# One product of every attention block: from VectorE to GpSimd

## The chip, the cores and the metric

The program runs on the 8 NeuronCores of one Trainium2 chip. Every core runs the same instructions on its own data: core 2b and core 2b+1 share batch element b, and each owns 2048 of its 4096 tokens. The cores do not exchange anything. The metric is the device time of the slowest core, in microseconds (us). The engines of a core are TensorE (PE in the profile, with its weight loads as PEld), VectorE (DVE), ScalarE (ACT), GpSimd (POOL) and SyncE (SP, which here only issues DMAs). Each engine executes its own list of instructions strictly in order, and waits for others by semaphores.

## The reference

One transformer layer in float32: a layer norm, attention with 16 heads of 64 dimensions and rotary positions, a second norm inside the attention part, a residual sum, a third norm, and a feed-forward part with an exact gelu.

```python
q = _apply_rope(q, cos, sin)
k = _apply_rope(k, cos, sin)
scores = jnp.einsum('bhqd,bhkd->bhqk', q, k) / jnp.sqrt(jnp.float32(D))
w = jax.nn.softmax(scores, axis=-1)
attn = jnp.einsum('bhqk,bhkd->bhqd', w, v)
...
x = x + _L0_attn_ref(_layernorm(x, axis=-1), ...)
x = x + _L0_ffn_ref(_layernorm(x, axis=-1), ...)
```

The change is in the division that the softmax needs: the kernel sums exponentials times v without dividing, and divides the finished sums of a block by the sum of its exponentials.

## The kernel before, in words

**Blocks and steps.** Attention runs as 32 blocks. A block is one pair of heads and 512 queries, and has 32 steps, one for 128 keys each; there are 1024 steps. In a step TensorE makes the scores (L999), ScalarE takes the exponential of 128x1024 of them into a ring of eight buffers (L1177), and TensorE multiplies a few steps later with v (L1026). The v matrix has a column of ones, so that row 64 of the accumulators in PSUM is the sum of the exponentials. All engines walk through one list of events (`SCHED`), which `schedule()` writes out by hand: every event has a place n on a step, and each engine picks the kinds of event that are its own.

**The end of a block.** For block j the list has seven events of kind "B", k = 0 to 6. The place of k = 1 to 6 is counted in steps after the block's last step (`END_LAGS`: 8, 14, 15, 19, 29 and 31, and for the last block of each query group 8, 11, 12, 15, 22, 24).
- k = 0: VectorE copies the accumulators (65x1024) from PSUM to `pvc` (L1413) and signals `pvf`. TensorE may not begin the sums of the next block before that. The copy itself waits for `ao` of the block before, since it overwrites `pvc`.
- k = 1: SP moves row 64 to `den8` (L794). k = 2: VectorE takes the reciprocals (L1418). k = 3 and 4: SP writes them to memory and reads them back, spread over 64 partitions, into `recb` (L804); the broadcast signals `rb`.
- k = 5: the product `ao_t = pvc[0:64] * recb[0:64]` (L1423, 64x1024, two float32 tiles in SBUF to a bfloat16 tile). It waits for `rb` and for `as` (the store of the block before, which reads `ao_t`), and signals `ao`.
- k = 6: SP stores the two heads (L811) after `ao`, and signals `as`.

**What else GpSimd does.** It squares and adds rotated queries and keys (L650, L651, L656, events "K"; TensorE sums them at L972 and VectorE takes a maximum at L1389). It issues casting weight loads (L560, L568, events "C", each held until the score step of its place has been made), loads of normalised tokens (L547, held by `item`) and of the second weight matrix (L632). For each of 16 groups of 128 tokens ("O" items) it loads x (L577) and makes three tiles from it (L588, L592, L593, events "XA"), which VectorE needs for the second norm.

**What else VectorE does.** It evacuates the items that TensorE makes between the steps (rotation L1225 to L1240, v at L1376, feed-forward sums at L1334), and the second and third norm of the O groups (L1249 to L1281, with L1268 and L1273 reading two SBUF tiles each). ScalarE makes the two deviations of a norm (L1146) in line with its exponentials, so a late moment of VectorE holds up the exponentials.

Of the kernel before, what the change touches and what calls it, by code (L numbers as in the profile page):

```python
# [10 lines left out]
ALU = mybir.AluOpType  # L11
# [292 lines left out]
def build_nc():  # L304
# [35 lines left out]
    sb = Sems(nc, st)  # L340
# [40 lines left out]
    with (  # L381
# [42 lines left out]
        q_t, ao_t, pvc = qao[:, 0:1024], qao[0:64, 1024:2048], pvcb[0:65, :]  # L424
# [81 lines left out]
        def whole(i, k):  # L506
            return k == 9 or k == (1 if i < ENDS[0] else 5)
# [18 lines left out]
        def _(gpsimd):  # L526
# [71 lines left out]
            for kind, i, k in SCHED:  # L598
                if kind == "S":
                    step = i + 1  # L600
                if kind == "C":
                    gpsimd.wait_ge(sb.h("scr"), step)
                    cast_weights(i)
                if kind == "W0":
                    gpsimd.wait_ge(sb.h("scr"), step)
                    if i == 0:
                        gpsimd.wait_ge(sb.h("item"), NBASE)
                        gpsimd.wait_ge(sb.h("evac"), NBASE)
                        gpsimd.wait_ge(sb.h("nsq"), len(ITS))
                        for par in range(2):  # L610
                            gpsimd.wait_ge(sb.h("kq%d" % par), 128 * len(ITS) // 2)
                        gpsimd.wait_ge(sb.h("pv"), PV_COUNT[8 * KC - 1])
                        gpsimd.wait_ge(sb.h("wc0"), 64)
                    if i < 4:
                        gpsimd.dma_start(
                            wo_t[:, i * 2048:(i + 1) * 2048],
                            wob_s[:, i * 2048:(i + 1) * 2048]).then_inc(sb.h("wol"), 16)
                    else:
                        src, dst = ((bo_d, bo_t), (gam_d, gam_t[:, :]), (bet_d, bet_t[:, :]))[i - 4]
                        gpsimd.dma_start(dst, src).then_inc(sb.h("vec"), 16)  # L620
                if kind == "X":
                    load_x(i)
                if kind == "XA":
                    add_x(i)
                if kind == "W2":
                    j = BLOCKS.index((2 + i, 3))
                    gpsimd.wait_ge(sb.h("scr"), min(step, NSTEP))
                    if i == 0 and k == 0:
                        gpsimd.wait_ge(sb.h("wc2"), 512)
                    if k == 0:  # L630
                        gpsimd.wait_ge(sb.h("pv"), PV_COUNT[KC * (j + 1) - 1])
                    gpsimd.dma_start(  # L632
                        w2_at(8 * i + k), w2b_s[:, (8 * i + k) * 1024:(8 * i + k + 1) * 1024],
                    ).then_inc(sb.h("w2l"), 16)
                if kind == "K":
                    it = i
                    e = stg[:, (it % 2) * 1024:(it % 2) * 1024 + 512]
                    o = stg[:, (it % 2) * 1024 + 512:(it % 2) * 1024 + 1024]
                    if it in GROUP_ITS[0][:-1]:
                        gpsimd.wait_ge(sb.h("evac"), R_ITEM[it] + 1)  # L640
                        if it >= 2:
                            gpsimd.wait_ge(sb.h("kq%d" % (it % 2)), 128 * (it // 2))
                            gpsimd.wait_ge(sb.h("sqb"), it - 1)
                        gpsimd.tensor_sub(e, rope_t[:, 0:512], rope_t[:, 1024:1536])
                        gpsimd.tensor_add(o, rope_t[:, 512:1024], rope_t[:, 1536:2048],
                                          ).then_inc(sb.h("rope"), 1)
                    gpsimd.wait_ge(sb.h("rope"), it + 1)
                    if it >= 1:
                        gpsimd.wait_ge(sb.h("sqs"), it)
                    gpsimd.tensor_mul(sq_t[:, 0:512], e, e).then_inc(sb.h("sqa"), 1)  # L650
                    gpsimd.tensor_mul(sq_t[:, 512:1024], o, o).then_inc(sb.h("sqb"), 1)  # L651
                    gpsimd.wait_ge(sb.h("sqa"), it + 1)
                    gpsimd.wait_ge(sb.h("sqb"), it + 1)
                    if it >= 2:
                        gpsimd.wait_ge(sb.h("nsq"), it - 1)
                    gpsimd.tensor_add(  # L656
                        sq_s[:, (it % 2) * 512:(it % 2) * 512 + 512],
                        sq_t[:, 0:512], sq_t[:, 512:1024]).then_inc(sb.h("sqs"), 1)
                if kind != "I" or not whole(i, k):
                    continue  # L660
                what, ld, arg = ITEMS[i]
                if i >= NBASE:
                    continue
                if i == LOAD_END[5]:
                    load_wkq(1)
                for later in range(8, len(LOADS)):
                    if i == LOAD_END[LN_BEFORE[later]]:
                        load_tokens(later)
                if i == LOAD_END[6]:
                    load_wv(1)  # L670
                if i == LOAD_END[9]:
                    load_wkq(2)
                if i == LOAD_END[17]:
                    load_wkq(3)
# [537 lines left out]
        def _(vector):  # L1212
# [72 lines left out]
            for kind, i, k in SCHED:  # L1285
# [116 lines left out]
                elif kind == "N":  # L1402
                    vector.wait_ge(sb.h("nm"), i + 1)
                    vector.tensor_reduce(  # L1404
                        negB_t[:, 2 * i:2 * i + 2],
                        ps[:, 3072:3076].rearrange("p (a b) -> p a b", b=2),
                        axis=AX.X, op=ALU.min).then_inc(sb.h("guard"), 1)
                elif kind == "B" and k == 0:
                    vector.wait_ge(sb.h("pv"), PV_COUNT[KC * (i + 1) - 1])
                    if i >= 1:  # L1410
                        vector.wait_ge(sb.h("ao"), i)
                        vector.wait_ge(sb.h("d8"), 16 * i)
                    vector.tensor_copy(pvc, ps[0:65, 2048:3072]).then_inc(sb.h("pvf"), 1)  # L1413
                elif kind == "B" and k == 2:
                    vector.wait_ge(sb.h("d8"), 16 * (i + 1))
                    if i >= 1:
                        vector.wait_ge(sb.h("rd"), 16 * i)
                    vector.reciprocal(rec8[:, :], den8[:, :]).then_inc(sb.h("r8"), 1)  # L1418
                elif kind == "B" and k == 5:
                    vector.wait_ge(sb.h("rb"), 16 * (i + 1))  # L1420
                    if i >= 1:
                        vector.wait_ge(sb.h("as"), 32 * i)
                    vector.tensor_tensor(ao_t, pvc[0:64, :], recb[0:64, :],  # L1423
                                         ALU.mult).then_inc(sb.h("ao"), 1)


            def results(p):
# [112 lines left out]
```

## Time and profile before

| what | value |
|---|---|
| three runs, the slowest core | 1682.03, 1718.99 and 1891.7 us, median 1718.99 |
| the profiled execution, its own time | 1681.61 us |
| its span on the slowest core (core 3) | 1680.0 us (the eight cores: 1663.6 to 1680.0) |
| busy share of the span | PE 93%, ACT 75%, DVE 39%, POOL 26% |
| mean granted TensorE clock of the cores | 0.989 to 0.993 of full speed |
| projections and norms only | 0 to about 165 us |
| attention, with projections between its steps | about 165 to 665 us |
| attention, with O and feed-forward items between its steps | about 665 to 1340 us |
| rest of the feed-forward part | about 1340 to 1680 us |

The busy shares are means over stages that have different limits. Whether an operation costs anything is read from who waits for it in its stage. In a timeline an entry in brackets is the idle time of the engine ahead of that instruction and what ended it; an instruction without one followed on the one before it on that engine. A duration can include time in which the instruction had been started but was held.

### The profile page before, as it was taken

What the parts mean: (1) busy time and instruction counts of PE and PEld (TensorE: products, weight loads), DVE (VectorE), ACT (ScalarE), POOL (GpSimd) and SP (SyncE); (2) the same over time, 40 slices, a digit from 0 to 9 for tenths busy, and PEclk for the clock granted to TensorE, in tenths of its full rate; (3) what the DMA queues carried; (4) which work ended last, traced back from release to release, by engine and by line L of the source; (5) the groups of instructions that cost most, each with busy time, mean ns of one, the idle gap of its engine ahead of it and who ended that gap; (6) DMA issues with size and microseconds to landing.
All of it is one profiled execution on the core that took longest, in us unless ns stands there. A gap on an engine that the chain in (4) does not pass through costs nothing.

```text
span 1680.0 us, 35900 instructions; the slowest of 8 cores (1663.6 to 1680.0 us)
## 1 busy us (share of the span) xinstructions
PE 1560.5 (93%) x11876; PEld 782.3 (47%) x11876; DVE 650.3 (39%) x913; ACT 1266.4 (75%) x1288; POOL 432.1 (26%) x420
## 2 busy tenths in 40 slices
PE   2998999799999999878999998999999978999997
PEld 1443555355555554333445544555455433444443
DVE  3895576344443675000632453222731213410001
ACT  3563999699999999999999988999999923340210
POOL 0654334243311333003302321002424021032101
PEclk9999999999999999999999999999999989999999
DMA  9978655879723343324357753445476487593512
GB/s 231 301 204 199 181 152 146 142 122 152 139 88 97 104 139 104 94 55 101 88 143 178 182 155 123 130 144 171 147 211 214 142 273 238 179 298 124 163 38 75
DMA packets 140556, 259.10 MB, mean 154 GB/s; under 512 B 41824, under 2 KB 84960, under 8 KB 136288
## 3 DMA queue, kind: packets, MB, share of 16 engines
q1 hardware_dynamic: 97472, 168.70, 33.4%
q0 software_dynamic: 42912, 88.09, 23.3%
q8 instruction: 109, 1.79, 0.4%
q14 instruction: 63, 0.52, 0.1%
HBM read 214.52 MB, written 77.73 MB: 174 GB/s over the span
## 4 chain that ended last, share of the span: by engine, by line
PE 67%; ACT 12%; DMA 9%; issue 5%; DVE 5%; SPq 1%; ACTq 0%; POOL 0%; DVEq 0%; POOLq 0%
PE ps L1026 22%; PE ps L959 20%; PE ps L999 10%; ACT ring L1177 10%; PE ps L1052 7%; PE ps L1096 3%; DMA wbuf<-wv 2%; DMA k_fm<-pre_s 2%; DMA csn<-pre_s 2%; PE ps L949 2%; DMA wbuf<-w1b_s 1%; PE ps L943 1%; DMA qao<-q_s 1%; DMA den<-pvcb 1%; SPq L777 1%
## 5 line engine op out<-in xcount | busy, mean ns | idle before, releaser
L1177 ACT ACTIVATE ring<-ps,negB_t 128x1024 bf16<-128x1024 f32 x1024 | 1096.2, 1116 | 79.4 <-PE ps L999 62.4
L1026 PE MATMUL ps<-ring,v_tm 64*65 64x512 bf16 x4096 | 624.1, 379 | 1.1 <-ACT ring L1177 0.5
L999 PE MATMUL ps<-qao,k_fm 64*128 64x512 bf16 x2048 | 413.5, 379 | 44.2 <-ACT ring L1177 40.9
L1026 PEld LDWEIGHTS ps<-ring,v_tm 64*65 64x65 bf16 x4096 | 245.4, 107 | 220.6 <-issue 93.7
L999 PEld LDWEIGHTS ps<-qao,k_fm 64*128 64x128 bf16 x2048 | 125.2, 94 | 177.0 <-issue 109.9
L959 PE MATMUL ps<-k_fm,wbuf 64*128 64x512 bf16 x1376 | 197.9, 378 | 0.0
L1334 DVE COPY csn<-ps 128x1024 f32<-128x1024 f32 x48 | 58.8, 1224 | 266.0 <-PE ps L959 246.8
L650 POOL TENSOR_TENSOR sq_t<-stg 128x512 bf16<-128x512 bf16 x48 | 56.7, 1182 | 241.4 <-DVE stg L1240 238.3
L959 PEld LDWEIGHTS ps<-k_fm,wbuf 64*128 64x128 bf16 x1376 | 80.3, 94 | 68.3 <-issue 33.7
L1432 DVE TENSOR_TENSOR pvcb<-ps,pvcb 128x1024 f32<-128x1024 f32 x8 | 9.8, 1222 | 212.6 <-PE ps L1052 191.8
L1225 DVE TENSOR_SCALAR rope_t<-ps,bkq_s 128x512 f32<-128x512 f32 x36 | 27.2, 755 | 137.6 <-PE ps L959 137.6
L1413 DVE COPY pvcb<-ps 65x1024 f32<-65x1024 f32 x32 | 39.1, 1221 | 105.1 <-PE ps L1026 105.1
L959 PE MATMUL ps<-k_fm,lnT 64*128 64x512 bf16 x512 | 73.6, 376 | 0.0
L568 POOL DMA_DIRECT2D w2b_s<-w x32 | 17.0, 530 | 194.6 <-PE ps L999 194.6
L959 PE MATMUL ps<-lnT,k_fm 64*128 64x512 bf16 x384 | 56.1, 384 | 9.4 <-DVE v_tm L1376 7.9
L949 PE MATMUL ps<-wbuf,lnT 128*128 128x512 bf16 x256 | 59.6, 379 | 0.7 <-DMA wbuf<-wv 0.7
L1376 DVE TENSOR_TENSOR v_tm<-ps,bvb_s 128x512 bf16<-128x512 f32 x64 | 41.3, 688 | 48.1 <-PE ps L959 41.4
L656 POOL TENSOR_TENSOR sq_s<-sq_t 128x512 bf16<-128x512 bf16 x48 | 55.4, 1153 | 10.0 <-POOL sq_t L651 8.3
L959 PE MATMUL ps<-lnT,wbuf 64*128 64x512 bf16 x384 | 55.0, 376 | 0.3 <-DVE negB_t L1404 0.3
L1207 ACT ACTIVATE k_fm<-ps,b_pt_s 128x512 bf16<-128x512 f32 x8 | 5.1, 684 | 62.6 <-PE ps L1096 62.6
L895 PE MATMUL ps<-ident_b,ring 128*128 128x128 bf16 x256 | 21.4, 232 | 32.7 <-ACT ring L1122 19.7
L1112 ACT COPY lnT<-ps 128x1024 bf16<-128x1024 bf16 x32 | 32.2, 1007 | 24.5 <-PE ps L895 24.4
(166 smaller groups left out, 1795.3 us busy)
## 6 DMA issues: line engine op xcount, KB each, us to landing
wbuf<-w1b_s SPq DMA_DIRECT2D x56, 512.0 KB, 5.3
pre_s<-csn SPq DMA_DIRECT2D x48, 512.0 KB, 5.3
lnT<-ln_s POOLq DMA_DIRECT2D x20, 1024.0 KB, 6.6
k_fm<-pre_s SPq DMA_DIRECT2D x27, 512.0 KB, 6.7
k_fm<-x SPq DMA_DIRECT2D x24, 512.0 KB, 10.5
csn<-pre_s SPq DMA_DIRECT2D x21, 512.0 KB, 7.1
csn<-csk SPq DMA_DIRECT2D x32, 256.0 KB, 3.8
csn<-snk SPq DMA_DIRECT2D x32, 256.0 KB, 4.4
```

Of the source, the lines that this page charges most:

```text
L650: gpsimd.tensor_mul(sq_t[:, 0:512], e, e).then_inc(sb.h("sqa"), 1)
L656: gpsimd.tensor_add(sq_s[:, (it % 2) * 512:(it % 2) * 512 + 512], sq_t[:, 0:512], sq_t[:, 512:1024]).then_inc(sb.h("sqs"), 1)
L949: last = tensor.matmul(banks(i)[k], lhs, rhs, start=(dc == 0), stop=(dc == NDC - 1))
L959: last = tensor.matmul(banks(i)[y], lhs, rhs, start=(dc == 0 and k == 0), stop=(dc == NDC - 1 and k == 5), tile_position=(half.start, 0))
L999: last = tensor.matmul(ps[:, b:b + 512], k_fm[half, p * S + kc * 128:p * S + kc * 128 + 128], q_t[half, (j % 2) * 512:(j % 2) * 512 + 512] ...
L1026: last = tensor.matmul(pv_b[hh][0:65, :], v_tm[half, v0:v0 + 65], ring[half, r0:r0 + 512], start=(kc == 0 and k == 0), stop=(kc == KC - 1 ...
L1052: last = tensor.matmul(ps[:, b:b + 512], h1_at(q, hc)[:, tok:tok + 128], w2_at(hc)[:, h * 512:(h + 1) * 512], start=(hc == 0), stop=(hc == ...
L1096: last = tensor.matmul(ps[:, b:b + 512], lhs, rhs, start=(dc == 0), stop=(dc == NDC - 1))
L1177: scalar.activation(ring[:, (n % RING) * 1024:(n % RING) * 1024 + 1024], ps[:, b:b + 1024], AF.Exp, bias=negB_t[:, p:p + 1], scale=0.125). ...
L1334: vector.tensor_copy(csn[:, (arg % 2) * 1024:(arg % 2) * 1024 + 1024], pair(i),).then_inc(sb.h("evac"), 1)
L1376: last = vector.tensor_add(v_r[:, 4 * vv:4 * vv + 4, kc + y, :].rearrange("p pr (h u) -> p pr h u", u=65)[:, :, :, 0:64], b.rearrange("p ( ...
L1413: vector.tensor_copy(pvc, ps[0:65, 2048:3072]).then_inc(sb.h("pvf"), 1)
```

## The change

The product of k = 5 leaves VectorE's walk through the list and enters GpSimd's. Its operands, its waits and its signal are the same.

```diff
@@ the walk of GpSimd (between "C"/"W0" loads and "X", "XA", "W2", "K")
+                if kind == "B" and k == 5:
+                    gpsimd.wait_ge(sb.h("rb"), 16 * (i + 1))
+                    if i >= 1:
+                        gpsimd.wait_ge(sb.h("as"), 32 * i)
+                    gpsimd.tensor_tensor(ao_t, pvc[0:64, :], recb[0:64, :],
+                                         ALU.mult).then_inc(sb.h("ao"), 1)
@@ the walk of VectorE
-                elif kind == "B" and k == 5:
-                    vector.wait_ge(sb.h("rb"), 16 * (i + 1))
-                    if i >= 1:
-                        vector.wait_ge(sb.h("as"), 32 * i)
-                    vector.tensor_tensor(ao_t, pvc[0:64, :], recb[0:64, :],
-                                         ALU.mult).then_inc(sb.h("ao"), 1)
```

Lines of GpSimd's walk from L624 on stand six lines lower in the changed kernel (L650 becomes L656, L632 becomes L638); the new product is L625.

GpSimd's list in the middle of the projections, around the product of block 3 (squares and sum of one rotated item, a casting load of w1, a token load, a load of projection weights), before:

```order
129 L650 TENSOR_TENSOR sq_t<-stg 128x512
130 L651 TENSOR_TENSOR sq_t<-stg 128x512
131 L656 TENSOR_TENSOR sq_s<-sq_t 128x512
132 L560 DMA w1b_s<-w1 128x4x256
133 L547 DMA lnT<-ln1_s 128x4096
134 L528 DMA wbuf<-wkq 128x8x512
```

and after the change:

```order
132 L656 TENSOR_TENSOR sq_t<-stg 128x512
133 L657 TENSOR_TENSOR sq_t<-stg 128x512
134 L662 TENSOR_TENSOR sq_s<-sq_t 128x512
135 L560 DMA w1b_s<-w1 128x4x256
136 L625 TENSOR_TENSOR qao<-pvcb,recb 64x1024
137 L547 DMA lnT<-ln1_s 128x4096
138 L528 DMA wbuf<-wkq 128x8x512
```

The product stands behind the squares, their sum and one casting load. On VectorE it stood directly behind the rotation that the squares wait for.

GpSimd's list around the products of blocks 21 to 25, after the change; before, the same rows stood there without the L625 rows:

```order
290 L568 DMA w2b_s<-w2 128x1024 x2
291 L625 TENSOR_TENSOR qao<-pvcb,recb 64x1024
292 L568 DMA w2b_s<-w2 128x1024
293 L625 TENSOR_TENSOR qao<-pvcb,recb 64x1024 x3
294 L577 DMA v_tm<-x 128x1024
295 L625 TENSOR_TENSOR qao<-pvcb,recb 64x1024
296 L588 TENSOR_SCALAR stg<-v_tm,rstd1,nb1 128x1024
297 L592 TENSOR_TENSOR stg<-stg,v_tm 128x1024
298 L593 TENSOR_TENSOR v_tm<-v_tm,bet_s 128x1024
299 L577 DMA v_tm<-x 128x1024
```

The load of x for one O group and its three tiles now stand behind the products of four blocks, where nothing in GpSimd's list held them back before.

GpSimd's list around the product of block 28, after the change (L638 are loads of the second weight matrix, L588 to L593 the tiles of O group 13):

```order
330 L588 TENSOR_SCALAR rope_t<-v_tm,rstd1,nb1 128x1024
331 L592 TENSOR_TENSOR rope_t<-rope_t,v_tm 128x1024
332 L593 TENSOR_TENSOR v_tm<-v_tm,bet_s 128x1024
333 L638 DMA v_tm<-w2b_s 128x1024 x2
334 L625 TENSOR_TENSOR qao<-pvcb,recb 64x1024
335 L638 DMA v_tm<-w2b_s 128x1024
```

Here the product comes behind the three tiles of an O group and two loads; on VectorE nothing of these stood ahead of it.

## Rows read from the trace of the kernel before

**Rows 1.** Groups by line, engine, shape: busy us, mean ns; idle before it.

```profile
L1423 DVE TENSOR_TENSOR qao<-pvcb,recb 64x1024 bf16<-64x1024 f32 x32 | 40.9, 1278 | 24.5 <-DMA recb<-rec_s 24.5
...
L592 POOL TENSOR_TENSOR rope_t<-rope_t,v_tm 128x1024 f32<-128x1024 f32 x10 | 24.3, 2425 | 1.5
...
L644 POOL TENSOR_TENSOR stg<-rope_t 128x512 bf16<-128x512 f32 x11 | 14.0, 1268 | 73.9 <-DVE rope_t L1361 68.0 <-DMA q_s<-stg 3.7 <-DMA k_fm<-stg 2.2
```

**Rows 2.** Waits of PE, 196 to 1350 us: total us, times, longest.

```profile
PE ps L959 <- DVE v_tm L1376: 7.9, 1, 7.9
```

**Rows 3.** Busy us by engine in one stretch: PE, PEld, DVE, ACT, POOL.

```profile
376.00:412.00 36.00, 36.00 (x322) 19.30 (x320) 17.11 (x25) 34.36 (x33) 13.40 (x15) 1.00 1.06 164
```

**Rows 4.** Timeline 234 to 246 us (start, duration): product 0, copy 1.

```profile
234.34 1.21 DVE L1423 TENSOR_TENSOR qao<-pvcb,recb 64x1024 bf16<-64x1024 f32 x1
234.63 1.82 POOL L650 TENSOR_TENSOR sq_t<-stg 128x512 bf16<-128x512 bf16 x1 [4.79 <-DVE stg L1240]
...
237.66 1.15 POOL L656 TENSOR_TENSOR sq_s<-sq_t 128x512 bf16<-128x512 bf16 x1 [0.20 <-POOL sq_t L651]
...
238.85 0.69 DVE L1228 TENSOR_TENSOR rope_t<-rope_t,csn 128x512 f32<-128x512 f32 x1
...
240.48 1.22 DVE L1413 COPY pvcb<-ps 65x1024 f32<-65x1024 f32 x1 [0.23 <-PE ps L1026]
...
242.66 0.34 PEld L1026 LDWEIGHTS ps<-ring,v_tm 64*65 64x65 bf16 x4
```

**Rows 5.** Timeline, copy 3, 318 to 331 us.

```profile
322.48 0.78 POOL L560 DMA_DIRECT2D w1b_s<-w  x1
...
323.94 1.22 DVE L1413 COPY pvcb<-ps 65x1024 f32<-65x1024 f32 x1 [1.67 <-PE ps L1026]
...
325.58 0.82 PE L959 MATMUL ps<-lnT,k_fm 64*128 64x512 bf16 x6 [1.46 <-DVE negB_t L1404]
```

**Rows 6.** Timelines of SP, POOL, DVE and ACT around product 16.

```profile
792.15 0.47 SPq L804 DMA_DIRECT2D recb<-rec_s  x1
...
812.96 0.53 POOL L568 DMA_DIRECT2D w2b_s<-w  x1
...
813.38 1.29 DVE L1268 SCALAR_TENSOR_TENSOR rope_t<-rope_t,mv,bvb_s 128x1024 f32<-128x1024 f32 x1 [0.17 <-DVE mv L1258]
814.77 1.28 DVE L1273 SCALAR_TENSOR_TENSOR v_tm<-rope_t,rs,v_tm 128x1024 f32<-128x1024 f32 x1
817.55 0.21 DVE L1258 BATCH_NORM_AGGREGATE mv<-bn 128x2 f32<-128x12 f32 x1
...
818.50 0.28 ACT L1146 ACTIVATE lv<-mv,eps_t 128x1 f32<-128x1 f32 x1
```

**Rows 7.** The same around product 26.

```profile
1186.21 1.07 POOL L632 DMA_DIRECT2D v_tm<-w2b_s  x2
...
1186.45 1.28 DVE L1268 SCALAR_TENSOR_TENSOR rope_t<-rope_t,mv,bvb_s 128x1024 f32<-128x1024 f32 x1 [0.17 <-DVE mv L1258]
...
1190.99 0.29 ACT L1146 ACTIVATE lv<-mv,eps_t 128x1 f32<-128x1 f32 x1
```

**Rows 8.** Timelines of POOL, DVE and PE, 1007 to 1020 us.

```profile
1011.54 3.32 POOL L593 TENSOR_TENSOR v_tm<-v_tm,bet_s 128x1024 f32<-128x1024 f32 x1
...
1012.77 3.18 DVE L1273 SCALAR_TENSOR_TENSOR v_tm<-rope_t,rs,v_tm 128x1024 f32<-128x1024 f32 x1
...
1019.60 0.39 PE L999 MATMUL ps<-qao,k_fm 64*128 64x512 bf16 x2 [2.84 <-ACT ring L1177]
```

**Rows 9.** Timelines of POOL and DVE around product 28.

```profile
1262.04 1.20 POOL L588 TENSOR_SCALAR rope_t<-v_tm,rstd,nb 128x1024 f32<-128x1024 f32 x1 [7.84 <-DMA v_tm<-x]
...
1267.98 1.67 POOL L632 DMA_DIRECT2D v_tm<-w2b_s  x3
...
1269.26 1.22 DVE L1413 COPY pvcb<-ps 65x1024 f32<-65x1024 f32 x1 [1.67 <-PE ps L1026]
```

**Rows 10.** Page, DMA issues: count, size, median us to landing.

```profile
wbuf<-w1b_s SPq DMA_DIRECT2D x56, 512.0 KB, 5.3
```

## The prediction

> **What bounds the kernel now.** I read the page first, then the groups by line, the waits of TensorE, and the busy times of short stretches; after that the timeline around every product of the old place (32 times), and the changed list of GpSimd beside it.
>
> By the groups [rows 1] the product costs VectorE 40.9 us in all, and VectorE stood 24.5 us idle ahead of it, waiting for the broadcast. Neither is time of the kernel. In the stretch of [rows 3], which is like most of the stage with projections, TensorE is busy for 36.00 of 36.00 us and ScalarE for 34.36; VectorE is busy for half of it. What TensorE waits for on VectorE between 196 and 1350 us is one large piece, 7.9 us [rows 2], and that is an evacuation that sat behind a late reciprocal (a transfer), not behind a product. So what leaves VectorE was hidden, and I book no gain for its 40.9 us. The question is where GpSimd's product ends, since the copy of the next block waits for it, and TensorE for the copy.
>
> **The price of one product.** No row shows GpSimd with two float32 tiles, a bfloat16 result and 64 partitions. The nearest is L644, the same types on 128x512: 1268 ns [rows 1], doubled for 1024 elements 2.54. L592 makes 1024 float32 elements in 2425 ns on average, some of them held up. From below, the bfloat16 sum L656 takes 1.15 for 512 [rows 4], doubled 2.30. I take 2.44, between the two upper rows; the ends are 2.30 and 2.54, and that 64 partitions are not cheaper is an assumption (VectorE needs 1.21 for its 64-partition product and 1.22 for its 65-partition copy [rows 4], where others have 128).
>
> **Where it lands in the projections.** Behind one another on GpSimd stand the squares, their sum and then the product. In [rows 4] the squares started at 234.63 and were stretched to 1.82 by VectorE's own product; the later ones of the same form show the plain length, and without the product they end 0.79 earlier. So the sum ends at 237.66 + 1.15 - 0.79 = 238.02, and the product runs to 240.46. At 238.75 VectorE wants L1228, which reads two SBUF tiles. The two engines hold each other up in such a case: in [rows 4] the squares wait for VectorE's product, in [rows 8] L1273 takes 3.18 in place of 1.28 [rows 6] beside L593, and L593 3.32. So L1228 starts at 240.46 and ends at 241.15. VectorE was ready for the copy 0.71 after L1228 (at 240.48 - 0.23, against 239.54), so the copy now starts at 241.86 and not at 240.48: 1.38 late. TensorE loads the next block's v 0.96 after the copy's end (242.66 against 241.70), so 0.4 us are lost. The same picture stands at products 1, 9, 10 and 11: 0.4 each, together **2.0**.
>
> In the stage with casting loads, products 2 to 5, a load stands ahead too. For copy 3 [rows 5] it ends at 322.48 + 0.78 - 0.79 = 322.47, the product at 324.91, and the copy starts 1.0 late. Behind this copy VectorE makes the bias of the next heads, on which TensorE already waits (1.46), so **1.0** is lost. At copies 4 to 6 the copy is also 1.0 late, but the 0.96 covers it: **0.1** in all. All products not named here or below end before the next copy by the same reckoning: **0**. What stands behind the product on GpSimd there are loads of tokens and casts, which come up to 2.5 us later and have a whole item in hand.
>
> **Where it lands among the norms.** Product 16: its broadcast is issued at 792.15, and GpSimd reaches it at 812.96 + 0.53 = 813.5 [rows 6], in the middle of a norm. L1268 has the tiles until 814.67, then the product takes them until 817.11, and L1273 starts 2.3 late. The moments, ready at 817.76 before, come at 820.1; ScalarE turns to them at 818.50, in line with its exponentials. It loses 1.6, and with two score banks TensorE loses it too: **1.6**. Product 26: GpSimd reaches it at 1187.3 [rows 7], again beside L1268. L1268 to the moments takes 4.38 in rows 6, so they were ready at 1190.83, 0.16 ahead of ScalarE; 2.4 late, they cost **2.2**.
>
> Product 28 stands behind the tiles of O group 13, which wait 7.84 us for x [rows 9]. They end at 1267.98, two loads of 0.56 follow, and the product runs from 1269.1 to 1271.5. Copy 29 started at 1269.26: 2.3 late, less 0.96: **1.35**. SP's store of the block holds its list that long. The load of w1 behind it is read 14 steps after the product's place; a step is 1.1 us (33 exponentials in 36 [rows 3]). The place was at 1262.04 - 7.84 + 7 x 1.1 = 1261.9, so the reader comes at about 1277.3, and the load, issued after 1271.5, lands 5.3 later [rows 10], at 1276.8 or a little after. I book 0; the bound is 2.
>
> **What is won.** Before, GpSimd ran ahead with the tiles of an O group until 1014.86, against a norm of another group: L1273 took 3.18, and TensorE then waited 2.84 for ScalarE [rows 8]. In the new list the products of blocks 22 to 25 stand ahead of these tiles, and a block has 32 steps of 1.1 us, so they come more than 100 us later. The collision goes: **-2.8**.
>
> At the end of attention the two last products may run earlier than on VectorE, where they stood behind an evacuation; TensorE waits for other transfers there: 0.
>
> The exclusive hold carries 1.6 + 2.2 and the 2.0. The row says so: the squares of [rows 4], started with 0.92 of VectorE's product to go, are 0.79 longer, about all of it. The Trainium skill (SBUF — State Buffer, "Who interferes with whom") states that a VectorE instruction with two SBUF inputs contends with a GpSimd instruction that reads SBUF, and that the loser is fully blocked, not throttled; the trace agrees within 0.13 us. If they shared instead, each norm would come about 1.2 late, and the sum would be some 3 us smaller.
>
> **Sum.** 2.0 + 1.0 + 0.1 + 1.6 + 2.2 + 1.35 - 2.8 = 5.45. With a product of 2.30, nine of these places (products 0, 1, 2, 9, 10, 11, 16, 26, 28) are 0.14 cheaper: 4.2; with 2.54 all twelve are 0.1 dearer: 6.7, and with the w1 load 8.7. Against the profiled execution's own 1681.6 us this gives **1687**. That execution agrees with the lowest of the three runs (1682.03); their median of 1718.99 is 37 us above it, so a median of few runs can lie far above any sum made here.
>
> **The rivals.**
>
> *Nothing is lost, the gain stays.* If the product is near 1.2 us, as on VectorE, or the product wins no hold over VectorE, copies come in time, and only the -2.8 is left: 1679. Since VectorE is then free at late reciprocals, and the loads of GpSimd are moved in time, the 7.9 us of [rows 2] could go too: 1671. For it: GpSimd is idle three quarters of the span. Against it: no row of GpSimd is as fast as that for two inputs. Chance 0.22.
>
> *The product is long.* One mechanism: GpSimd's walk through two float32 inputs into bfloat16 takes twice what I read, 4.9 us. At 12 places the reserve is used up already, and at some of the others soon after, so I count 12.5 us for every further us: 1687 + 2.46 x 12.5 = 1718, 2.2% slower. It decides from about 4.7 us on. For it: the row is unseen, and tiles of [rows 8] took 3.32 when held; against it: L644 has the same types. Chance 0.08, and 0.13 for something between (3 to 4.5 us, or SP's list held so long that w1 comes late more than once), 1694 to 1714.
>
> *The forecast*, 1683 to 1693, has 0.57.
>
> **How the numbers follow.** Two per cent is about what a measurement of this kernel can tell from no change; that is 1648 and 1715. Faster by that would need more than everything VectorE does on the path: 0.02. Slower has the long product and the top of the case between: 0.09. Same: 0.89. The range goes from the 7.9 of the first rival at 1671 to the price of the second at 1718.
>
> **What would show it.** L625 on GpSimd at 2.3 to 2.5 us; copies 1, 2, 10, 11 and 12 starting about 1.4 after the last sums, with L1228 near 2.3 in place of 0.69; TensorE waiting for copies (L1026 or L959 after VectorE) some 4 us in all; ScalarE waiting 1.6 and 2.2 for the moments at about 819 and 1191; no wait of 2.84 near 1019; copy 29 released by GpSimd. It is wrong if L625 is far from 2.44, if VectorE's two-input operations keep their lengths beside it, or if the broadcasts of products 16 and 26 land later than I assume.

## The result and the profile after

The changed kernel takes 1689.7 us (median of 7 runs, 1687.0 to 1692.7). Against the runs of the kernel before on the same chip the ratio is 1.0030, with a 95% interval of 1.0016 to 1.0045: 5 us slower, which is no change by the 2% that I had set. The median of 1718.99 that stood at the top is not what it is compared with: among the runs of either kernel some find the cores of one die, or two neighbouring cores, at a lower TensorE clock and take longer, and the comparisons leave out the longest of these, as the readings below leave out four cores of e1 and of e9.

The profiled execution took 1691.51 us, span 1690.0 on core 5 (the eight cores: 1675.8 to 1690.0). The product's row in the groups by line, and that of the copy (busy us, mean ns; idle time before it and what ended it):

```profile
L625 POOL TENSOR_TENSOR qao<-pvcb,recb 64x1024 bf16<-64x1024 f32 x32 | 75.7, 2364 | 180.2 <-DMA recb<-rec_s 179.9
...
L1419 DVE COPY pvcb<-ps 65x1024 f32<-65x1024 f32 x32 | 39.1, 1221 | 137.9 <-PE ps L1032 123.6 <-POOL qao L625 14.1
```

The product takes 2.36 us; my 2.44 was 3% high. VectorE's mean of 1278 ns [rows 1] has one product of 3.36 us in it; the other 31 take 1.21 or 1.22, so GpSimd needs 1.95 times as long. The Trainium skill (GPSIMD Engine Reference, "3. Performance versus the Vector engine") puts a float32 addition of two tiles at 1.96 times VectorE's time, and the trace agrees. Copies now wait for the product, 14.1 us in all. TensorE's waits in 196 to 1350 us (total us, times, longest; its waits for exponentials, 39.6 us before and 39.8 now, are left out):

```profile
PE ps L965 <- DVE v_tm L1382: 10.3, 1, 10.3
PE ps L965 <- DVE negB_t L1410: 2.9, 2, 2.5
PE ps L965 <- DMA wbuf<-w1b_s: 1.6, 1, 1.6
PE ps L1032 <- DVE pvcb L1419: 1.5, 3, 0.8
```

Against the kernel before on its core 3 the one large wait has grown from 7.9 [rows 2] to 10.3, and the two for the bias from 1.8 to 2.9 in all. The waits for copies and the 1.6 for a load of w1, which stands behind product 28, are new.

**A table of steps.** Where the time went is read most sharply from block to block: the time between the first v load of TensorE (PEld at L1026, now L1032) behind one copy and behind the next, as a mean over the eight cores, changed kernel less kernel before. At most places the cores agree within 0.1 us, and steps that the change does not reach agree to 0.01. I took it twice, from the profile above and from that of a second execution (run e15 below).

| step up to copy | forecast | first profile | second profile |
|---|---|---|---|
| 1, 2, 10, 11, 12 | 2.0 | 2.6 | 2.3 |
| 3 | 1.0 | **5.1** | **3.9** |
| 4 to 6 | 0.1 | 0.8 | 0.8 |
| 7, 13, 18 | 0 | 0.5 | 0.2 |
| 17 (product 16) | 1.6 | 1.95 | 2.2 |
| 22, 23 | -2.8 | **-4.0** | **-4.0** |
| 27 (product 26) | 2.2 | 2.7 | 2.4 |
| 29, 30 (product 28) | 1.35 | 0.9 | 1.05 |
| all | 5.45 | 10.5 | 8.9 |

These sums are of the mean core of one execution each; the timed runs compare the slowest core of many and give 5 (2.7 to 7.6). On the mean of the eight cores the timed runs of e15 stand 6.4 us above those of the kernel before beside them (1679.9 against 1673.5), so the sums of the table are some us high. Its large entries vary most: the step of copy 3 from core to core (41.0 to 48.3 us before, 45.7 to 53.0 after), that of copy 23 in the kernel before (38.9 to 43.2).

**The late copies** look as forecast. Product 0 and copy 1, core 5, timelines of GpSimd, VectorE and TensorE's weight loads (start, duration; in brackets the idle time ahead and what ended it):

```profile
239.01 1.15 POOL L662 TENSOR_TENSOR sq_s<-sq_t 128x512 bf16<-128x512 bf16 x1 [0.20 <-POOL sq_t L657]
240.12 2.35 POOL L625 TENSOR_TENSOR qao<-pvcb,recb 64x1024 bf16<-64x1024 f32 x1
...
241.03 1.98 DVE L1234 TENSOR_TENSOR rope_t<-rope_t,csn 128x512 f32<-128x512 f32 x1
...
243.76 1.22 DVE L1419 COPY pvcb<-ps 65x1024 f32<-65x1024 f32 x1
...
245.20 0.17 PEld L1032 LDWEIGHTS ps<-ring,v_tm 64*65 64x65 bf16 x4 [0.47 <-issue]
```

L1234 takes 1.98 where it took 0.69 [rows 4]: it is held until the product ends at 242.47. The copies 1, 2, 10, 11 and 12 start 1.1 to 1.4 us later behind the last sum of their block than before (means of the eight cores).

**The norms** too. Products 16 and 26, core 5, timelines of GpSimd, VectorE and ScalarE:

```profile
823.62 2.35 POOL L625 TENSOR_TENSOR qao<-pvcb,recb 64x1024 bf16<-64x1024 f32 x1
...
823.36 3.71 DVE L1274 SCALAR_TENSOR_TENSOR rope_t<-rope_t,mv,bvb_s 128x1024 f32<-128x1024 f32 x1 [0.17 <-DVE mv L1264]
...
830.25 0.30 ACT L1152 ACTIVATE lv<-mv,eps_t 128x1 f32<-128x1 f32 x1 [1.45 <-DVE mv L1264]
...
1194.16 2.65 POOL L625 TENSOR_TENSOR qao<-pvcb,recb 64x1024 bf16<-64x1024 f32 x1
...
1194.71 3.19 DVE L1279 SCALAR_TENSOR_TENSOR v_tm<-rope_t,rs,v_tm 128x1024 f32<-128x1024 f32 x1
...
1199.76 0.30 ACT L1152 ACTIVATE lv<-mv,eps_t 128x1 f32<-128x1 f32 x1 [1.86 <-DVE mv L1264]
```

ScalarE waits 1.45 and 1.86 for the moments (forecast 1.6 and 2.2); L1274 and L1279 stand at 3.7 and 3.2 in place of 1.28 [rows 6, 7].

**Copy 3** is the step that I sized wrong. Core 5, timelines of GpSimd, SP, VectorE and TensorE:

```profile
289.28 1.45 POOL L554 DMA_DIRECT2D wob_s<-wo  x2
...
292.75 0.69 SPq L800 DMA_DIRECT2D den<-pvcb  x1
...
297.47 1.41 POOL L554 DMA_DIRECT2D wob_s<-wo  x2
...
307.28 0.20 DVE L1424 RECIPROCAL rec<-den 128x8 f32<-128x8 f32 x1 [13.36 <-DMA den<-pvcb]
...
309.26 1.47 PE L965 MATMUL ps<-lnT,k_fm 64*128 64x512 bf16 x6 [10.26 <-DVE v_tm L1382]
...
331.57 1.22 DVE L1419 COPY pvcb<-ps 65x1024 f32<-65x1024 f32 x1 [2.76 <-POOL qao L625]
...
333.21 0.82 PE L965 MATMUL ps<-lnT,k_fm 64*128 64x512 bf16 x6 [2.55 <-DVE negB_t L1410]
```

The last two rows are the forecast: TensorE waits 2.55 for the bias, 1.1 more than the 1.46 of [rows 5]. The other 4 us stand ahead of them. The transfer of the sums of block 2 (`den`) is issued at 292.75, and the reciprocal that waits for it starts at 307.28: a flight of 14.5 us. VectorE runs in order, so the evacuation of v behind the reciprocal is late, and TensorE waits 10.26 for it. This is the wait of [rows 2] that I had called "a transfer, not a product" and left alone. In the kernel before, the same rows on core 0:

```profile
285.60 1.45 POOL L554 DMA_DIRECT2D wob_s<-wo  x2
...
289.16 0.61 SPq L794 DMA_DIRECT2D den<-pvcb  x1
...
294.55 1.42 POOL L554 DMA_DIRECT2D wob_s<-wo  x2
...
298.52 0.20 DVE L1418 RECIPROCAL rec<-den 128x8 f32<-128x8 f32 x1 [7.52 <-DMA den<-pvcb]
...
300.51 1.46 PE L959 MATMUL ps<-lnT,k_fm 64*128 64x512 bf16 x6 [4.29 <-DVE v_tm L1376]
```

Here the flight is 9.4 us. Over the eight cores it was 7.4 to 12.2 before (one over 11) and 7.7 to 14.5 after (four over 11); TensorE's wait for v rose from 4.0 to 7.1 on the mean. Beside it stand the casting loads of wo, two pairs of them, 8.95 us apart before and 8.19 after. That gave **theory A**: the late copy 2 moves the first squares, the first pair and den 0.8 us back, but not the second pair, so den has less time until the second pair comes on top of it. **Theory B**: den's flight is drawn anew each time, and this profile was an accident. **Theory C**: the product itself holds something up at block 2.

### The profile page after: what moved, and what is told of

Same layout as the page of the kernel before. It is cut to its first block, busy times and chain, and to the rows that moved or that the text cites. A ratio compares the mean times of both kernels' runs of the same rounds, so it can differ in the third digit from the quotient of the medians.

```text
span 1690.0 us, 35900 instructions; the slowest of 8 cores (1675.8 to 1690.0 us)
## 1 busy us (share of the span) xinstructions
PE 1566.0 (93%) x11876; PEld 784.5 (46%) x11876; DVE 622.2 (37%) x881; ACT 1268.7 (75%) x1288; POOL 498.4 (29%) x452
## 4 chain that ended last, share of the span: by engine, by line
PE 67%; ACT 10%; DMA 9%; DVE 6%; issue 5%; SPq 1%; POOL 1%; ACTq 0%; DVEq 0%; POOLq 0%
PE ps L1032 21%; PE ps L965 20%; PE ps L1005 10%; ACT ring L1183 9%; PE ps L1058 7%; DMA k_fm<-pre_s 4%; PE ps L1102 3%; PE ps L955 3%; DMA k_fm<-x 1%; DMA wbuf<-w1b_s 1%; DMA den<-pvcb 1%; DMA qao<-q_s 1%; DMA csn<-pre_s 1%; PE ps L978 1%; DVE v_tm L1279 1%
## 5 line engine op out<-in xcount | busy, mean ns | idle before, releaser
L1032 PE MATMUL ps<-ring,v_tm 64*65 64x512 bf16 x4096 | 627.3, 380 | 2.5 <-DVE pvcb L1419 1.5
L1005 PE MATMUL ps<-qao,k_fm 64*128 64x512 bf16 x2048 | 415.3, 380 | 44.6 <-ACT ring L1183 41.1
L1032 PEld LDWEIGHTS ps<-ring,v_tm 64*65 64x65 bf16 x4096 | 245.8, 107 | 225.1 <-issue 100.7
L625 POOL TENSOR_TENSOR qao<-pvcb,recb 64x1024 bf16<-64x1024 f32 x32 | 75.7, 2364 | 180.2 <-DMA recb<-rec_s 179.9
L656 POOL TENSOR_TENSOR sq_t<-stg 128x512 bf16<-128x512 bf16 x48 | 49.7, 1035 | 233.0 <-DVE stg L1246 230.8
L965 PE MATMUL ps<-lnT,k_fm 64*128 64x512 bf16 x384 | 57.0, 388 | 12.8 <-DVE v_tm L1382 10.3
```

Source lines behind the costliest of these rows:

```text
L625: gpsimd.tensor_tensor(ao_t, pvc[0:64, :], recb[0:64, :], ALU.mult).then_inc(sb.h("ao"), 1)
L965: last = tensor.matmul(banks(i)[y], lhs, rhs, start=(dc == 0 and k == 0), stop=(dc == NDC - 1 and k == 5), tile_position=(half.start, 0))
L1005: last = tensor.matmul(ps[:, b:b + 512], k_fm[half, p * S + kc * 128:p * S + kc * 128 + 128], q_t[half, (j % 2) * 512:(j % 2) * 512 + 512] ...
L1032: last = tensor.matmul(pv_b[hh][0:65, :], v_tm[half, v0:v0 + 65], ring[half, r0:r0 + 512], start=(kc == 0 and k == 0), stop=(kc == KC - 1 ...
```

## The experiments

Each was compared with runs of the kernel before on the same chip. Steps are those of the table.

**e1: only the products of blocks 0 and 1 on GpSimd.** In GpSimd's walk `and i in ON_POOL`, in VectorE's the old branch with `and i not in ON_POOL`.

```diff
+ON_POOL = [0, 1]
-                if kind == "B" and k == 5:
+                if kind == "B" and k == 5 and i in ON_POOL:
```

> Only the products of blocks 0 and 1 run on GpSimd, the other 30 on VectorE. In the changed kernel the step up to copy 3 is 5.1 us longer than before (mean of the eight cores), of which 1.1 is the late copy itself; the other 4 come from the transfer of the sums of block 2 (den), which flew 12.9 to 14.5 us on four of the cores. Theory A (shift): copies 1 and 2 are late, all that follows is moved by 1.2 us, and den falls worse among the two pairs of casting loads of wo. Then copy 1 is 0.4 and copy 2 0.8 longer, copy 3 about 4 longer, the wait for negB stays 1.46, and nothing else changes: about 5 us slower than before, ratio 1.003. Theory B (chance): den's flight is drawn anew in every execution. Then copies 1 and 2 are the same 0.4 and 0.8, copy 3 is anything from -3 to +4, about 1 us slower in the median. Theory C (the product of block 2 holds up something itself): copy 3 at 0, 1 us slower.

Measured: ratio 0.9999 (0.9970 to 1.0027), which decides nothing. On cores 4 to 7 of its profile steps 1 and 2 are 0.4 and 0.6 longer, flights of den are 8.1, 14.4, 7.9 and 11.7 us, and the step up to copy 3 is 47.7 on the mean, 3.4 over the mean of the kernel before; the wait for the bias is 1.46. This is A, without a product at block 2 (so not C), but on four cores.

**e2 and e3: casting loads of wo exchanged with the w1 loads behind them**, in the changed kernel and in the kernel before.

```diff
-            ev.append(("C", 2 * (c - 13) + (t == 6), 0))
+            m = 2 * (c - 13) + (t == 6)
+            ev.append(("C", m + 4 if m < 4 else m - 4 if m < 8 else m, 0))
```

> The changed kernel, with the four casting loads of wo exchanged against the four loads of w1 behind them, so that the loads around the end of block 2 are those of half the size, as at all later blocks. If the stall ahead of copy 3 is den behind the loads of wo (theories A and B), den lands within some 4 us, TensorE's wait for v_tm goes, and the step up to copy 3 falls from 49.3 to 38 to 40 us: about 10 us faster than the changed kernel, 1680. If the product itself holds something up there (theory C), the step stays 4 us longer than in the kernel before with the same exchange.

> The kernel before with the same exchange of loads, the control. By theories A and B its step up to copy 3 falls from 44.3 to some 37 to 39 us, 5 to 7 us faster than before, 1677; and the changed kernel with the exchange stands 5 to 6.5 us above it, which is the forecast sum with the measured sizes of the other terms. By theory C it stands 10 above.

Measured: e2 1.0000 (0.9959 to 1.0042), e3 0.9976 (0.9948 to 1.0004), medians 1682.1 and 1677.9. Den flies 3.8 to 5.4 us in e2 and 4.1 to 5.9 in e3, TensorE's wait for v is gone or under 1.2, and the step up to copy 3 is 41.2 in e2 and 38.6 in e3. So the loads of wo are the cause of the long flight; they cost the kernel before 5.6 us at copy 3 as well. Two things were not expected: e3 lost 2.5 again at copies 4 and 5, where the loads of wo now are; and e2 stands 2.6 above e3 at copy 3, of which the late copy explains 1.05 and small waits for v 0.3. Most of the rest is TensorE's clock. Behind the same wait two cores of e2 go on differently (timeline of TensorE, cores 4 and 0, and a stretch of each: PE, PEld, DVE, ACT, POOL busy, granted clock, DMA share, GB/s):

```profile
314.99 1.07 PE L966 MATMUL ps<-lnT,k_fm 64*128 64x512 bf16 x6 [2.50 <-DVE negB_t L1411]
...
315.00:321.00 6.00, 6.00 (x41) 2.65 (x43) 0.00 (x0) 3.21 (x3) 0.75 (x1) 0.72 1.07 223
```

```profile
318.05 0.82 PE L966 MATMUL ps<-lnT,k_fm 64*128 64x512 bf16 x6 [2.51 <-DVE negB_t L1411]
...
318.00:324.00 6.00, 5.95 (x54) 3.03 (x56) 0.00 (x0) 4.32 (x5) 0.76 (x1) 1.00 1.00 210
```

On core 4 the granted clock falls to a mean of 0.72 in the 6 us after the wait, and 41 matmuls are made there; on core 0 it stays at 1.00, and 54 are made. The steps of these cores are 41.1 and 39.5.

**e4: GpSimd's product only where it made no copy late** (as e1, `ON_POOL` = 6 to 8, 12 to 15, 17 to 25, 27, 29 to 31).

> GpSimd makes the product only where it made no copy late: blocks 6 to 8, 12 to 15, 17 to 25, 27 and 29 to 31; VectorE makes it for 0 to 5, 9 to 11, 16, 26 and 28. If each late copy costs by itself, only the gain at copy 23 is left: 3.7 us faster than before, ratio 0.998, with copy 3 at 0 (theories A and C) or anywhere within 3 us (B). If the product on GpSimd costs something that the table of steps doesn't show, or the freed VectorE is worth something, the ratio is off from that by it.

Measured: 0.9966 (0.9940 to 0.9993). Steps 22 and 23 are -4.0, copies 1, 2, 10 to 12 and 27 to 30 are back at their old times, copy 3 stands at 43.9 (44.3 before), flights 6.8 to 9.6 us; the sum of the steps is -3.7. Each late copy costs by itself, and the gain is there without them: faster than both kernels.

**e5: the kernel before, with the second pair of wo loads directly behind the first.**

```diff
+        if n == 107:
+            ev += [("C", 2, 0), ("C", 3, 0)]
-        if t in (2, 6) and 13 <= c < 31:
+        if t in (2, 6) and 13 <= c < 31 and n not in (109, 113):
```

> The kernel before (all products on VectorE), with the third and fourth casting load of wo taken from behind the next squares to directly behind the first two. Theory A, sharpened: den takes long where the second pair of these loads is issued less than about 4.8 us behind it; in the changed kernel copy 2 is late, so the first squares, with the first pair and den behind them, come 0.8 us late while the second pair does not, and this distance shrinks from 8.95 to 8.19 us between the pairs. Then here, where the second pair comes ahead of den or with it, den flies 12 to 15 us on all eight cores, the step up to copy 3 is 49 to 52 us in place of 44.3, and the kernel is 4 to 7 us slower than before, ratio 1.003 to 1.004, with nothing of the change in it. Theory B (chance, or any other reason): the flights stay mixed, 7 to 12 us, and the ratio is within 1.001.

Measured: 1.0035 (0.9999 to 1.0071), den's flights 13.3 to 16.8 us on all eight cores, step up to copy 3 51.1 (48.5 to 55.5), 6.8 over the kernel before. Core 4:

```profile
286.42 1.45 POOL L556 DMA_DIRECT2D wob_s<-wo  x2
288.39 1.35 POOL L556 DMA_DIRECT2D wob_s<-wo  x2 [0.53 <-PE ps L1001]
...
292.06 0.63 SPq L796 DMA_DIRECT2D den<-pvcb  x1
...
308.88 0.20 DVE L1420 RECIPROCAL rec<-den 128x8 f32<-128x8 f32 x1 [17.05 <-DMA den<-pvcb]
...
310.87 1.46 PE L961 MATMUL ps<-lnT,k_fm 64*128 64x512 bf16 x6 [13.82 <-DVE v_tm L1378]
```

The stall of the changed kernel is there, larger, with every product on VectorE: the place of the second pair sets it, as theory A needs.

**e6: the changed kernel, with the second pair and all casting loads behind it 8 steps later.**

```diff
-        if t in (2, 6) and 13 <= c < 31:
-            ev.append(("C", 2 * (c - 13) + (t == 6), 0))
+        if t in (2, 6) and (c == 13 or 15 <= c < 32):
+            ev.append(("C", 2 * (c - 13 - (c > 13)) + (t == 6), 0))
```

> The changed kernel with the second pair of casting loads of wo two places (8 steps) later. Theory A: den flies 7 to 9.6 us on all eight cores; of the 5.1 us at copy 3 there remain the 1.1 of the late copy and up to 1.5 where TensorE's clock falls behind it: the step is 45 to 47 us in place of 49.3, and the kernel 2.5 to 4 us faster than the changed kernel, 1.001 of before. Theory B: four of eight cores still see flights above 11 us, and the time stays at 1.003.

Measured: flights 7.3 to 10.7 us, step up to copy 3 46.9 (forecast 45 to 47), and the sum of the steps is 8.0 in place of 10.5. So with copy 2 late, but the second pair far behind, no flight is long. The times do not show it: 1.0064 (1.0006 to 1.0121), since six of its twelve runs lie at 1705 to 1711 us, where two or four cores alone are that long. The profile is of a run at 1690, so the gain of this edit rests on the profile.

**e7 and e12: e4 with the four wo loads spread, one per block**; e7 at the place 5 of every 8 casting loads, e12 at place 6 (four steps later).

```diff
+            m = 2 * (c - 13) + (t == 6)
+            x = m // 8 if m % 8 == 5 and m < 32 else 4 + m - len([y for y in (5, 13, 21, 29) if y < m])
+            ev.append(("C", x, 0))
```

> The kernel with GpSimd's product in the free blocks only, and the four casting loads of wo spread out, one behind the end of each of blocks 2 to 5. If the stall ahead of copy 3 is those loads, it goes (44 to 38.5, as in the control), without the new stalls of 1.8 us at copy 5 that came where the four stood together: 3.7 + 5.6 = 9.3 us faster than the kernel before, ratio 0.9945, faster than both kernels. If the total of casting traffic is what counts, the stalls return at copies 4 to 7 and the ratio stays at 0.997.

> GpSimd's product in the free blocks only, and the four casting loads of wo one per block, now four steps further back than in the earlier spread (between the broadcast of one block and den of the next, 10 steps behind the one and 11 ahead of the other). If a single load of wo disturbs only the small transfer that is issued just ahead of it or with it, neither copy 3 (38.5 in place of 44.3) nor copy 5 (36.5) stalls: 3.7 + 5.7 = 9.4 us faster than the kernel before, ratio 0.9945, and cumulated -9.4 at copy 30. If it disturbs whatever small transfer is the next, a stall of 3 to 6 us is back at one of copies 3 to 7 and the ratio stays at 0.997.

Measured: e7 0.9951 (0.9910 to 0.9992), e12 0.9956 (0.9937 to 0.9974). Copy 3 is at 38.6 in both, 5.7 won; but copy 5 loses 5.6 in e7 and 2.8 in e12, and the sums of all steps are -3.6 and -5.5. The second reading of both expectations is the right one: a load of wo slows the next small transfer. In e12, where each of the four loads is issued 4 to 5 us ahead of den, den lands 12.0 to 13.7 us after its issue at blocks 3 to 6 (means of the cores; 7.4 to 9.6 in e4). In e7 the one that costs was the broadcast of block 4 (VectorE and TensorE, core 0):

```profile
389.81 1.22 DVE L1432 TENSOR_TENSOR qao<-pvcb,recb 64x1024 bf16<-64x1024 f32 x1 [7.29 <-DMA recb<-rec_s]
...
392.90 1.46 PE L968 MATMUL ps<-lnT,k_fm 64*128 64x512 bf16 x6 [4.63 <-DVE v_tm L1385]
```

Here it is the product on VectorE that waits and holds up the evacuation behind it. A product on GpSimd would not stand ahead of that evacuation; no run has tried it.

**e8: the changed kernel, with the product 26 steps behind the block's end in place of 29.**

```diff
-END_LAGS = [(8, 14, 15, 19, 29, 31), (8, 11, 12, 15, 22, 24)]
+END_LAGS = [(8, 14, 15, 19, 26, 31), (8, 11, 12, 15, 22, 24)]
```

> The changed kernel with the product's place 26 in place of 29 steps behind the block's end, so that it stands ahead of the squares and the casting load it stood behind. If the late copies come from that place in GpSimd's list and not from the length of the product, copies 1, 2, 10, 11, 12 and 13 are at their times of before (2.9 us in all), copy 3 loses its 1.1 and the clock's fall behind it, den gets back its distance, and product 26 is done before the norm (2.7): 7 to 10 us faster than the changed kernel. Product 16 keeps its 1.9, product 28 most of its 1.3. All in all 0.999 to 1.000 of before. If the broadcast is not there yet, the product holds up the squares behind it, and copies come late in another way, with GpSimd waiting for recb.

Measured: 1.0006 (0.9977 to 1.0035). Copies 1, 2 and 10 to 13 are within 0.1 of their old times, and with copy 2 in time den's flights are 7.0 to 10.3 and copy 3 at 43.8: the whole 5.1 is gone. Copy 17 keeps its 1.8, as expected. Wrong were the last products: copy 27 stays 2.7 late, and copies 28 to 30 lose 2.1, more than before the edit. Product 26, timelines of GpSimd, VectorE and ScalarE, core 3:

```profile
1176.22 2.36 POOL L625 TENSOR_TENSOR qao<-pvcb,recb 64x1024 bf16<-64x1024 f32 x1
...
1175.90 3.77 DVE L1274 SCALAR_TENSOR_TENSOR rope_t<-rope_t,mv,bvb_s 128x1024 f32<-128x1024 f32 x1 [0.17 <-DVE mv L1264]
...
1182.93 0.30 ACT L1152 ACTIVATE lv<-mv,eps_t 128x1 f32<-128x1 f32 x1 [2.44 <-DVE mv L1264]
```

Three steps earlier in the list is only one load of 0.54 earlier in time there, since GpSimd comes from a load that waits for its score step; the product now meets L1274 in place of L1279.

**e9 to e11: the reciprocal two steps later** (its write two, the read one), behind the evacuation of v at block 2, with the free blocks (e9), the changed kernel (e10) and the kernel before (e11).

```diff
-END_LAGS = [(8, 14, 15, 19, 29, 31), (8, 11, 12, 15, 22, 24)]
+END_LAGS = [(8, 16, 17, 20, 29, 31), (8, 11, 12, 15, 22, 24)]
```

> GpSimd's product in the free blocks only, and the reciprocal of every block two steps later in the lists (16 steps behind the block's end in place of 14; its write 17, the read 20), so that at block 2 it stands behind the evacuation of v and not ahead of it. If TensorE's stall ahead of copy 3 is VectorE waiting for den in order, it goes here although den flies as long as before: step 3 at 38.5 to 39.5 in place of 44.3, no wait for v_tm, and with the 3.8 at copy 23 the kernel is 8 to 9.5 us faster than before, ratio 0.9945 to 0.995. If den's late landing costs in another way (the broadcast of block 2, the squares, SP's list), part of the 5.7 stays at copy 3 or comes back at copy 4.

> The changed kernel with the reciprocal as in the run before it. By theory A den is still slow on about half of the cores, but nothing waits for it: at copy 3 only the product's own lateness is left, 1.1 and up to 1.5 for the clock, so the step is 39.6 to 41.5 in place of 49.3, and the kernel 8 to 9.5 us faster than the changed one, 0.998 of before.

> The control: the kernel before with the reciprocal two steps later. Step 3 at 38.5, 5.7 us faster than before, ratio 0.9965. The changed kernel with the same edit then stands above it by the change's own terms without den: 0.4 + 0.8 + 1.1 to 2.6 at copies 1 to 3, 0.6 at 4, 1.7 at 10 to 13, 1.95 at 17, 2.7 at 27, 0.9 at 29 and 30, less 4.0 at 22 and 23: 6 to 7.5 us.

Measured: 0.9986 (0.9959 to 1.0013), 1.0110 (1.0055 to 1.0165, from four runs, two of them at 1710 us) and 0.9997 (0.9987 to 1.0007); copy 3 at 43.5 (cores 0 to 3), 44.1 and 43.3. All three expectations of copy 3 failed. The in-order wait was not the whole price: the write, the broadcast and the product come behind den, so the wait moves on. TensorE's waits up to 420 us, core 0 of e11 and of e10:

```profile
PE ps L979 <- DVE v_tm L1376: 3.5, 1, 3.5
```

```profile
PE ps L965 <- DVE negB_t L1410: 5.3, 1, 5.3
```

In e11 TensorE waits for the next evacuation of v, which on VectorE stands behind the product, and that waits 6.38 us for the broadcast; in e10 for the bias behind the copy, which waits 5.49 for the late product.

**e13 and e14: the load of the next queries four steps later** (`kc == 8` becomes `kc == 12` at the event "Q"), in the kernel before and with the free blocks; **e15: the changed kernel again.**

> The kernel before with the load of the next block's queries (qao from q_s, 128 KB) four steps later, so that on SP's queue it stands behind den and not directly ahead of it; so far the two landed within 1 us of each other. If den waits for that load in its queue, den lands within 5 us, the step up to copy 3 falls from 44.3 to 39 to 41 and the ratio to 0.997. If the casting loads slow every transfer alike, den still flies 7 to 12 us, step 44, ratio 1.000.

> The same with GpSimd's product in the free blocks only: by the first reading 7.5 us faster than before (3.8 at copies 22 and 23, the rest at copy 3), 0.9955; by the second 3.7 us, 0.998.

> The changed kernel once more, for a second profile of it. If its late copy 2 is what lengthens den's flight, flights above 11 us show on two to five of the eight cores again (in profiles with copy 2 in time they showed on 1 of 32), and the step up to copy 3 is 47 to 50 us; if the first profile was an accident, 45.4 (44.3 and the late copy's 1.1).

Measured: e13 0.9997 (0.9953 to 1.0042), den's flights 6.2 to 9.9 us, copy 3 at 43.6. e14 0.9947 (0.9915 to 0.9980), copy 3 at 43.2, sum of the steps -4.1: by the table the second reading, which the interval alone does not tell. So the query load is not what den waits for; the casting loads slow the small transfers as such. e15: 1.0034 (0.9999 to 1.0069), flights of 14.1, 8.6, 7.8, 11.5, 14.7, 9.1, 7.8 and 10.2 us, copy 3 at 48.2. No accident: with copy 2 late, 11 of 28 cores have flights over 11 us (this kernel twice, e1, e10); with copy 2 in time, 1 of 32 (before, e4, e8, e11), and none of 16 in e13 and e14. Theory B falls.

Which cores are hit still differs from one execution to the next, and the distance by which den is issued ahead of the second pair tells part of it. On the mean it is 5.3 us before, 4.5 and 4.7 in the two profiles of the changed kernel. Over the 80 cores of all profiles above that keep the pairs at their places (four cores only of e1 and e9), den lands 6.0 to 9.8 us after its issue where the distance is 5.0 us or more (47 cores), and 6.4 to 14.5 where it is less (33 cores); all 12 above 11 are among the latter. The line at 5.0 was drawn with these results in view, and what decides among the 33 is open.

## Why the prediction was right or wrong

- *What leaves VectorE is worth nothing.* Right: no step is shorter but 22 and 23, by the collision that I had named, and 7 by 0.2.
- *The price of one product*, 2.44: 2.36. Right.
- *Copies 1, 2, 10, 11, 12*, 2.0: 2.3 to 2.6. Right in mechanism (product behind the squares, L1234 held); copies 2 and 12 cost 0.6 to 0.9 each, the others 0.2 to 0.4. TensorE's plain waits for copies came to 1.5 on core 5, not 4, and 0.3 of them stand at copy 29.
- *Copy 3*, 1.0: **5.1 and 3.9. This is the step that failed.** The 1.0 itself was there (1.1). I priced the lateness of copy 2 by TensorE alone, and took "the 7.9 is a transfer" for a reason that the change could not touch it. But the transfer is issued behind the first rotation that follows copy 2, and the second pair of casting loads is held by a score step, so a copy that is late moves the one against the other: 4.0 and 2.8 us in the two profiles, of which TensorE's longer wait for v is 3.1 and 2.2. e5 makes the stall without the change, e8 takes it away by having copy 2 in time, e6 shortens it by moving the second pair away, and e2 and e3 end it by taking the loads of wo away. The rest of these 4 us fits the lower clock after the wait, which no run took by itself.
- *Copies 4 to 6*, 0.1: 0.8. The reserve of 0.96 that I subtracted does not hide all of a late copy. *Copy 13*, 0: 0.3; it starts in time itself, and the loss goes with the late copy 12 (gone in e8).
- *Products 16 and 26*, 1.6 and 2.2: 1.95 to 2.2 and 2.4 to 2.7, by the mechanism named; ScalarE's waits were 0.15 and 0.3 shorter than forecast, and the steps longer.
- *Product 28*, 1.35 and a bound of 2 for the w1 load: 0.9 to 1.05. On core 5 TensorE waited 1.6 for w1, the wait that I had booked at 0, and only 0.3 for the copy.
- *What is won*, -2.8: **-4.0**. The wait of 2.84 is gone as forecast. The term took TensorE's one wait on core 3 for the whole loss. Behind it ScalarE had waited again, for the new scores (before, core 3, ScalarE):

```profile
1023.53 1.11 ACT L1177 ACTIVATE ring<-ps,negB_t 128x1024 bf16<-128x1024 f32 x1 [1.02 <-PE ps L999]
```

On this core the step of copy 23 fell by 4.6, from 42.8 to 38.2; 2.84 and 1.02 are most of that. By core the gain is 0.7 to 5.0, since the collision of the kernel before varies, and 3.8 is the mean of one profile: in e3, e5, e11 and e13, all with these products on VectorE, the step is 41.5 to 43.3 (42.0 before). The 0.2 at copy 22 is no gain of the change; it stands in e1 and e11 too.

- *The total*, 1687: 1689.7 and 1689.0 in two sets of runs. Two mis-sized terms, +2.9 to +4.1 and -1.2, partly cancel; the rest of the difference is small terms, nearly all of one sign. That the timed 5 us lies so near to the sum of 5.45 is in part luck: the steps add up to 8.9 and 10.5.
- *The rivals.* The product was neither short nor long. "The 7.9 could go too" had the wrong sign: it grew.

## What to carry to other kernels

An operation moved to a slower engine costs where someone waits for its end; a table of steps over all cores, before against after, finds most of these places to some tenths of a microsecond and says at once where a forecast is off. Steps that vary by themselves, copies 3 and 23 here, need more than one profile. A wait for a transfer is not out of reach of a change in compute: ask which issues move with the change and which do not. And moving only those operations that had reserve (e4, 0.9966, and with some transfers moved besides e12, 0.9956, and e14, 0.9947) keeps the gain that the whole move gives back.

## What the runs showed of the hardware

- At the end of block 2 a 4 KB transfer on SP's queue flies 3.8 to 5.9 us beside casting loads of w1 (256 KB each in the profile's issues; e2, e3), 7.3 to 10.7 with one pair of loads of wo (512 KB each) near it (e6) and 13.3 to 16.8 with two pairs (e5), though these are issued by GpSimd, on another queue. The Trainium skill (DMA: Bandwidth & Descriptors, "Queues, rings and completion order") says that a DMA engine takes turns between its queues, a packet at a time. By the turns alone a small transfer would hardly notice how many packets wait in the other queue; e5 shows that it does. Without a load of wo it is not always quick either: at blocks 3 to 6 of the kernel before, beside loads of w1 and of tokens, den lands 7.4 to 9.3 us after its issue (means of the cores).
- What den waits for shows in the landings. The kernel before, core 0, the DMA issues at 286.34 (the second load of wo) and at 289.16 (size, us from issue to landing):

```profile
wob_s<-wo POOLq DMA_DIRECT2D x1, 512.0 KB, 11.9
...
den<-pvcb SPq DMA_DIRECT2D x1, 4.0 KB, 9.2
```

The load lands at 298.2 and den at 298.4. On all eight cores of this kernel den lands 0.2 to 0.5 us behind the second load of the first pair, and 0.4 to 0.7 behind it on the four cores of the changed kernel where its flight is short. On the other four that load lands 14.7 to 15.8 us after its issue, and den 1.4 to 2.3 behind it. So the small transfer comes in with the loads issued ahead of it; by which mechanism, these runs do not tell.

- After waits of 2.5 us TensorE's granted clock fell on some cores and not on others: at copy 3 on seven of eight in e2, on three of eight in each profile of the changed kernel. After the wait of 10.26 in the changed kernel, core 5 (columns as above):

```profile
305.00:308.00 3.00, 0.00 (x0) 0.00 (x0) 0.69 (x2) 0.00 (x0) 0.00 (x0) 0.50 1.02 147
308.00:312.00 4.00, 2.74 (x14) 1.24 (x16) 1.89 (x5) 0.27 (x1) 0.00 (x0) 0.50 0.58 87
312.00:318.00 6.00, 6.00 (x43) 2.80 (x40) 0.00 (x0) 4.20 (x5) 0.75 (x1) 0.73 0.46 75
```

It stands at 0.50, the lower of its levels (1.2 of 2.4 GHz), while TensorE has nothing to do and when it takes up work again; the first six matmuls take 1.47 in place of 0.82. A wait of a few us is dearer than its length.
